# Causal attention on PE: scores and transpositions taken head by head inside a group of two heads

**Profile.** How to read it: one execution, slowest core, us unless ns; L and a number is a source line. 1 busy time by engine, 2 the same in 40 slices (tenths; PEclk the granted TensorE clock), 3 DMA queues, 4 the chain that set the end, 5 groups by cost and what they waited for, 6 DMA issues and landing times. The chain is left out here.

```text
span 451.9 us, 8276 instructions
## 1 busy us (share of the span) xinstructions
PE 421.0 (93%) x3016; PEld 314.7 (70%) x3023; DVE 333.8 (74%) x657; ACT 250.6 (55%) x587; POOL 196.1 (43%) x190
## 2 busy tenths in 40 slices
PE   7999899789999799999999987979999999999995
PEld 4594566658885488877788854637777777777773
DVE  5856798784556688888988877787687776866862
ACT  2521666417302388998888923237466466556642
POOL 5517999520002695224000017206566556655662
PEclk9999999997999989999999999888999999999999
DMA  7100000000000664000000004100210201200001
GB/s 250 62 1 1 0 3 1 1 0 2 0 1 12 143 155 113 2 1 2 1 1 2 3 6 148 58 1 1 70 51 20 70 15 58 72 0 0 2 0 46
DMA packets 8200, 15.57 MB, mean 34 GB/s; under 512 B 1376, under 2 KB 3936, under 8 KB 8032
## 3 DMA queue, kind: packets, MB, share of 16 engines
q1 hardware_dynamic: 8016, 14.64, 11.3%
q10 hardware_dynamic: 144, 0.41, 0.3%
HBM read 9.80 MB, written 0.52 MB: 23 GB/s over the span
## 5 line engine op out<-in xcount | busy, mean ns | idle before, releaser
L422 POOL TENSOR_TENSOR fal<-probT,fah 128x512 fp32r<-128x512 f32 x64 | 84.3, 1317 | 73.3 <-ACT fah L560 73.3
L514 ACT ACTIVATE probT<-ps,snm 128x512 f32<-128x512 f32 (+3 forms) x128 | 66.2, 528 | 15.6 <-DVE snm L824 15.4
L936 DVE TENSOR_TENSOR probT<-sg,ps 128x512 f32<-128x512 f32 x64 | 43.9, 686 | 36.5 <-ACT sg L569 36.0
L569 ACT ACTIVATE sg<-ps 128x512 f32<-128x512 f32 x64 | 38.0, 595 | 50.7 <-PE ps L262 50.5
L325 POOL TENSOR_SCALAR vare<-mv 128x4 f32<-128x4 f32 x12 | 2.7, 228 | 132.0 <-DVE mv L596 132.0
L260 PE MATMUL ps<-xnTh,fwh 128*128 128x512 f32 x128 | 54.7, 428 | 3.1 <-DVE probT L938 3.1
L1197 PE MATMUL ps<-khead,reps 96*128 96x368 f32 (+4 forms) x224 | 51.2, 328 | 4.2 <-POOL khead L395 1.9
L824 DVE TENSOR_REDUCE snm<-ps 128x2 f32<-128x512 f32 (+2 forms) x64 | 51.3, 822 | 1.7
L262 PE MATMUL ps<-xnTh,fwl 128*128 128x512 f32 x128 | 51.6, 403 | 0.0
L261 PE MATMUL ps<-xnTl,fwh 128*128 128x512 f32 x128 | 51.4, 402 | 0.0
L1197 PEld LDWEIGHTS ps<-khead,reps 96*128 96x128 f32 x224 | 38.5, 198 | 12.7 <-issue 6.7
(11 more groups left out here) (211 smaller groups left out, 866.6 us busy)
## 6 DMA issues: line engine op xcount, KB each, us to landing
fw<-in_fgu SPq DMA_DIRECT2D x8, 512.0 KB, 3.7
reps<-qhigh SPq DMA_DIRECT2D x16, 128.0 KB, 2.4
fw<-in_fdn SPq DMA_DIRECT2D x8, 256.0 KB, 4.0
w<-in_w SPq DMA_DIRECT2D x1, 1024.0 KB, 8.8
kreps<-xnTh SPq DMA_DIRECT2D x16, 64.0 KB, 2.0
reps<-qlow SPq DMA_DIRECT2D x8, 128.0 KB, 2.4
wts<-in_wts SPq DMA_DIRECT2D x1, 520.0 KB, 7.1
x<-in_x SPq DMA_DIRECT2D x2, 256.0 KB, 3.0
```

Source lines behind the costliest of these rows:

```text
L422: pool.tensor_tensor(fal[:, k % 2, i], fa[:, k % 2, i], fah[:, k % 2, i].bitcast(F32), ALU.subtract).then_inc(f_al, 1)
L514: last = act.activation(sprob[:, par, j, at:at + w], ps[:, 2 * par + j, at:at + w], ACT.Exp, bias=snm[:, par, m + j:m + j + 1], accum_out= ...
L569: act.activation(sg[:, n_ % 2], ps[:, 2 * (n_ % 2)], ACT.Silu).then_inc(f_s, 1)
L936: link(dve.tensor_tensor(fa[:, k % 2, i], sg[:, n_ % 2], ps[:, 6 + k % 2], ALU.mult))
```

**Starting point.**

- time, median of 3: 455.2 us (453.75 to 455.21)
- time of the profiled execution: 453.88 us
- its span: 451.9 us
- PE busy over the span: 421.0 us, 93%
- DVE busy: 333.8 us, 74%
- ACT busy: 250.6 us, 55%
- POOL busy: 196.1 us, 43%

**Reference program.**

```
q = (x @ Wq) ; k = (x @ Wk) ; v = (x @ Wv)          # split into 16 heads of 8
a_k = rel_emb[clip(|r[None, :] - r[:, None]|, 0, 16)]
scores = einsum('bhqd,bhkd->bhqk', q, k) * a_k
scores = where(causal, -inf, scores)
attn = softmax(scores / sqrt(8), axis=-1)
ctx = einsum('bhqk,bhkd->bhqd', attn, v)
return ctx @ Wo + bo
```

**Patch.** The functions `scores` and `turns` (the transpositions) take one head instead of looping over both, and the loop over groups alternates: scores of head 0 of group n+2, transpositions of head 0 of group n, then the same for head 1. The signal `s_s` is still given once a group, behind head 1's scores. All waits, banks and matmuls are the same, and nothing on DVE, ACT or POOL changes.

```diff
-                def scores(n):
+                def scores(n, j):
...
-                    for j in range(2):
-                        i_ = 2 * pair + j
-                        if n >= 2:
-                            pe.wait_ge(s_e, 2 * n - 3 + j)
-                        dst = ps[:, 2 * par + j]
...
-                    last.then_inc(s_s, 1)
-
-                def turns(n):
+                    i_ = 2 * pair + j
+                    if n >= 2:
+                        pe.wait_ge(s_e, 2 * n - 3 + j)
+                    dst = ps[:, 2 * par + j]
...
+                    if j:
+                        last.then_inc(s_s, 1)
+
+                def turns(n, j):
                     kind, par = of_group(n)[1], n % 2
-                    for j in range(2):
-                        m = 2 * n + j
-                        if m >= 3:
-                            pe.wait_ge(s_pt[m % 3], m // 3)
...
-                        pe.wait_ge(s_e, m + 1)
...
-                        last.then_inc(s_t, 1)
+                    m = 2 * n + j
+                    if m >= 3:
+                        pe.wait_ge(s_pt[m % 3], m // 3)
...
+                    pe.wait_ge(s_e, m + 1)
...
+                    last.then_inc(s_t, 1)
...
-                scores(0)
-                scores(1)
+                for n in range(2):
+                    for j in range(2):
+                        scores(n, j)
                 for n in range(B * GROUPS):
-                    if n + 2 < B * GROUPS:
-                        scores(n + 2)
-                    turns(n)
+                    for j in range(2):
+                        if n + 2 < B * GROUPS:
+                            scores(n + 2, j)
+                        turns(n, j)
                     if n and n % 2 == 0:
                         values(n - 2)
```

More of the change, by code:

```diff
@@ L1206, in scores @@
-                    last.then_inc(s_s, 1)
-                def turns(n):
-                    kind, par = of_group(n)[1], n % 2
-                    for j in range(2):
-                        m = 2 * n + j
-                        if m >= 3:
-                            pe.wait_ge(s_pt[m % 3], m // 3)
-                        elif m:
-                            pe.wait_ge(p_low[1], m + 1)
-                        pe.wait_ge(s_e, m + 1)
-                        for i in range(UNIT[kind] // P):
-                            last = pe.transpose(ps[:, 4 + m % 3, i * P:(i + 1) * P], sprob[:, par, j, i * P:(i + 1) * P], ident)
-                        last.then_inc(s_t, 1)
+                    i_ = 2 * pair + j
@@ new lines, in scores, with qk @@
+                    if n >= 2:
+                        pe.wait_ge(s_e, 2 * n - 3 + j)
+                    dst = ps[:, 2 * par + j]
+                    def qk(v, c, k0, k1, to, **flags):
+                        return pe.matmul(dst[:, to:to + k1 - k0], reps[:, b, pair // 2, v, c * P:(c + 1) * P],
+                                         khead[:, i_, k0:k1], **flags)
+                    c = NC - 1 - kind
+                    qk(QA, c, 0, c * P - CLIP, 0, start=True, stop=True)
+                    pe.matmul(dst[:, at:at + w], identb, maskb[:, 0:w], start=True, stop=False)
@@ new lines, in scores @@
+                    last = qk(QS, c, c * P - CLIP, (c + 1) * P, at, start=False, stop=(kind < 2))
+                    if kind == 2:
+                        last = qk(QS, 0, 0, P, at + WL, start=False, stop=True)
+                    if j:
+                        last.then_inc(s_s, 1)
+                def turns(n, j):
+                    kind, par = of_group(n)[1], n % 2
+                    m = 2 * n + j
+                    if m >= 3:
+                        pe.wait_ge(s_pt[m % 3], m // 3)
+                    elif m:
+                        pe.wait_ge(p_low[1], m + 1)
+                    pe.wait_ge(s_e, m + 1)
+                    for i in range(UNIT[kind] // P):
+                        last = pe.transpose(ps[:, 4 + m % 3, i * P:(i + 1) * P], sprob[:, par, j, i * P:(i + 1) * P], ident)
+                    last.then_inc(s_t, 1)
```

**Forecast.** PE was taken as nearest to a bound, busy 92.0 of 95 us. 455.2 + 4.8 - 2.3 = 457.7 us at full price, 455 if most slips fall into existing waits; 456.5 us was taken, range 452 to 460.

**After the run.** Slower: a run takes 0.86% more time than it did.

The changed kernel took 458.87 us (median of 4 runs, 458.14 to 460.27) against 455.2 us: a ratio of 1.0086, 95% interval 1.0056 to 1.0117. It is 3.7 us slower. The profiled execution took 458.14 us, with a span of 456.1 us.

What follows compares the result with a forecast made beforehand.

Steps and rivals of the forecast that it cites:

- The way of the loss: Causal attention: the signal for both heads' scores comes later, DVE and what follows it slide, PE waits for copies; slower 0.40.
- about 0.45: Signal to DVE that both heads' scores are done: later by half of 0.83 to 1.06 us in PE's order.
- PE's work is not changed: Causal attention on PE: the same matmuls run in another order; PE busy for 92.0 of 95 us.
- DVE and ACT slide against PE: Behind the later scores signal: exponentials and copies of transposed blocks slide by up to 0.45 us against PE.
- PE then stands at DVE's copies, at two places in six groups, 4.8 us at most: Ahead of values matmuls and transpositions: 16 places over 48 groups, up to 0.3 us each, 4.8 us at most.
- About half of the 4.5 us of waits for exponentials comes back: PE's idle time before a head's scores, 4.5 us in 16 waits: about half won, 2.3 us off the time.
- the filled wait: Second head's scores: first head's transpositions fill their wait, which comes back elsewhere when the path through DVE and ACT sets the pace.
- slips fall into waits that exist: Causal attention: if most slips fall into existing waits, the time is 455 us instead of 457.7; 456.5 was taken.

**Why the prediction was right, and which of its terms were off.**

The forecast was slower, 456.5 us within 452 to 460; measured were 458.87 us against 455.2. The way of the loss was named rightly, but its size was not: 1.3 us were forecast and 3.7 measured, and a range of 8 us that reaches from a gain of 3.2 to a loss of 4.8 us, with a chance of 0.40 for slower, says little about the size.

- **The main cause.** PE signals "scores of this group are ready" once for both heads. Taking scores and transpositions head by head puts one head's transpositions, 0.31 or 0.42 us of weight loads (the prediction had about 0.45), ahead of that signal. DVE starts later by that much, its copy comes later, and PE stands for the copy. With PE's order left as it was and only this signal moved behind two or three transpositions, the kernel took 458.43 us against 455.45, 3.0 us of the 3.7 that the change costs, and the attention stage grew by 3.1 us where the change makes it 3.5.
- **"PE's work is not changed."** Right: PE was busy less in the same 95 us of the stage (87.66 against 92.0 us), and the stage grew from 104.9 to 108.4 us. Over six groups PE's waits grew by 0.79 us and the time by 0.55, so the work in between did not grow.
- **"DVE and ACT slide against PE."** Right: DVE's waits for scores went from 9.6 to 11.6 us and ACT's for maxima from 7.1 to 11.0.
- **"PE then stands at DVE's copies, at two places in six groups, 4.8 us at most."** Right in the places, too small in size: this is the term that was missed most. The weight loads' waits for DVE's copies rose from 3.2 to 8.8 us in 95 us of the stage, by 5.6. The values matmuls waited 0.60 us where they had waited 0.36, and a second head's transposition 0.60 where it had not waited: 0.84 us more in six groups, where twice 0.3 had been allowed. Counted from the start of DVE's multiplication at 210.46 us, its copy was done after 2.19 us, as the prediction had it (2.2), but PE was at that transposition after 1.64 us and not 1.8, since it no longer waits for the second head's exponential. The 4.2 us that the prediction gave for these waits before counted two of them both on PE and on its weight load; the loads alone had 3.2. With DVE's copy moved into the gap ahead of the late scores, the kernel with the new order took 454.79 us against 455.45 before, so all of the loss came back. The same move in the old order, where DVE must wait for a transposition behind both heads' scores, took 461.19 us; it pays only together with the new order.
- **"About half of the 4.5 us of waits for exponentials comes back", 2.3 us.** Partly right. The second head's scores, which had waited 0.24 us once in six groups, no longer wait, but the first head's wait grew from 0.35 to 0.39 us and a new wait of 0.15 us stands elsewhere. All waits ahead of scores together fell from 8.5 to 7.7 us in 95 us of the stage, by 0.8. And the filled wait did come back elsewhere, as the prediction had named but not priced: PE now waits 0.60 us at the transposition right behind those scores. Taking 456.5 and not 457.7 us, on the ground that slips fall into waits that exist, failed: the delays add up, 0.55 us in each six groups, and even 457.7 was too low.
- **What the prediction did not see** is that the loss is a loop from DVE's copy through PE's matmuls and the signal back to DVE, so that it adds up, and that the order in all groups counts for it. In the changed kernel DVE falls behind at two groups in six, by 0.30 and 0.40 us, and 0.15 comes back in the two groups after them. With the new order in only the 16 of the 48 groups that make those two signals late, it falls behind by as much there, but 0.42 us comes back, and the stage grew by 1.7 us; with the new order in the other 32, it grew by 2.1 us. In the groups where the delay shrinks DVE had waited for scores before (0.20 and 0.40 us), and an early signal lets it use that slack.

The Trainium skill, in "Perfetto Trace Analysis", section "Optimization Strategy", says that the same gap repeating on the engine that should be saturated can mean that there isn't enough PSUM or SBUF for the next tile. The trace agrees in kind: the gap of 0.60 us ahead of a transposition is a wait for one of three banks to be copied out, and comes once in six groups. No further bank was needed to close it; the copy only had to be made earlier. The same section of the Trainium skill advises to find the semaphore that such a gap waits on and the instruction that updates it, and to make that dependency start sooner. The moved copy did this, and the stage went from 108.4 to 104.0 us.

**What to carry to other kernels.**

Reordering the saturated engine's work changes when its signals go out, even if it does the same work. When a block is moved between the last piece that a consumer needs and the signal, add its length (here 0.31 to 0.42 us) to every loop through that consumer, and ask whether the consumer was already waiting there: here it was, and the 0.24 us wait that was filled came back as one of 0.60 us right behind. If the early block is to pay, give the consumer something that the early block makes possible, as DVE's copy ahead of its wait for scores did here.

**What the runs showed of the hardware that was not expected.**

Changing between score matmuls and transpositions twice as often costs PE nothing that can be seen. A round of two heads' scores and two heads' transpositions begins with these weight loads, before:

```profile
199.98 0.19 PEld L1197 LDWEIGHTS ps<-khead,reps 96*128 96x128 f32 x1 [0.20 <-issue]
...
201.53 0.19 PEld L1197 LDWEIGHTS ps<-khead,reps 96*128 96x128 f32 x1
```

and after, for the same group:

```profile
200.36 0.19 PEld L1196 LDWEIGHTS ps<-khead,reps 96*128 96x128 f32 x1 [0.20 <-issue]
...
201.88 0.19 PEld L1196 LDWEIGHTS ps<-khead,reps 96*128 96x128 f32 x1
```

The round takes 1.55 us in the old order and 1.52 us in the new one, with no wait inside either. Over the six groups of above, with the listed waits taken out, it is 13.17 - 1.89 = 11.28 us in the old order and 13.72 - 2.68 = 11.04 us in the new one.
